# A zero fill moved from the sync queue to GpSimd, and two weight copies moved ahead on ScalarE, in a fused two-layer gated cross-attention kernel

## The chip, the cores and the metric

The kernel runs on one core of a Trainium2 chip, in one launch. The metric is the device time of a run in microseconds; lower is better. One further execution is taken by the hardware profiler. Its own time is compared with its span (first to last instruction) below.

## The reference, cut to what matters

Two layers, each an attention with a gate and a feed-forward part with a gate, work on `x` of shape 8 x 112 x 256 (896 rows). The parts that the change touches are the routed feed-forward of the first layer and the gated experts of the second.

```python
# layer 0 feed-forward: shared part plus top-2 of 12 experts
ys = geglu(xf @ Ws1 + bs1) @ Ws2 + bs2
top_val, top_idx = top_k((xf @ Wr + br) / 1.5, 2); top_w = softmax(top_val)
yE[e] = geglu(xf @ We1[e] + be1[e]) @ We2[e] + be2[e]
x = x + tanh(g_ffn[0]) * (ys + sum_k top_w[k] * yE[top_idx[k]])

# layer 1 feed-forward: 8 experts weighted by a softmax over distances
xe = einsum('ti,eir->ter', x, Vg); proj = einsum('ter,eir->tei', xe, Vg)
rw = softmax(-norm(x[:, None] - proj, axis=-1))
w  = rw where rw > 1/8 and in the top 2 (or the best one), divided by its sum
x = x + tanh(g_ffn[1]) * (x_n @ Wp.T + bp + sum_e w[e] * (x_n @ We[e].T + be[e]))
```

## The kernel before, in words

The work is six phases; each is one block in which every engine has an instruction list of its own. At the end of a block all engines meet, and the next block starts when the last of them has come. The phases that matter here:

- **route** (148 to 210 us of the profiled execution). TensorE does the shared feed-forward. VectorE finds, for each row, its two experts and a slot in a list sorted by expert, cut into tiles of 200 rows (`SLOT`); each expert has at least one tile. `m.first_tile` holds each expert's first tile, the total number of tiles (index `E0`) and how many of the at most 20 tiles are left unused plus one (index `E0 + 1`). GpSimd writes the rows to their slots in DRAM (`xg`) with 16 indirect DMAs. SyncE's queue loads the first tile (`load_slots`), and then writes zeros from the tile `m.none` over the unused result tiles of `y` in DRAM, in a register loop (L769). GpSimd set `m.none` to zero early in the phase (L777).
- **expert** (210 to 374 us). A hardware loop over six pairs of experts; TensorE multiplies one tile of 200 rows after the other with weights that are loaded two experts ahead: `w1` from ScalarE's queue (L248) once the expert two before it in the same buffer is done, `w2` from SyncE's (L257). VectorE copies a finished tile to `y_rows`, SyncE's queue stores it to `y` (`store`, L1019). After its last store SyncE reads `m.first_tile` once more and waits until the zero writes have landed (`hold` on `none_out`). GpSimd adds the shared result to `x` and then issues eight reads of the keys for the later attention (L1047), one for each tile that ScalarE has turned, and waits for them.
- **soft attention** (374 to 554 us). It begins with TensorE projecting the context of batches 2 to 7 (L278, L283), while GpSimd gathers the experts' rows with 16 indirect DMAs (L1289) once all stores of `y` have landed, and then sets `qd` to zero (L1291). VectorE adds the gathered rows (L1398) and normalises (L1411).
- **gated experts** (554 us to the end). The weights of the 8 experts lie in four pairs. For a product in split precision ScalarE copies the high part of a pair (`high_expert(q)`, L1825), GpSimd subtracts it to get the low part (L1797), and TensorE's `experts(q)` (L1966) waits for the low part. Then GpSimd splits the pretrained weights (L1788, L1790) and the biases (L1802 to L1805). Beside this runs the gate: squares of the rows (`norms`, ScalarE, L1829), copies of the summed products (`copy_sums`, L1821), the distances `r2` on VectorE (L1871, L1875), their root on ScalarE (L1838), an exponential (L1843, for which ScalarE loads another table at L1839), then a chain on VectorE with two steps on GpSimd (L1808, L1810) that ends in the weights `w64` (L1913). TensorE turns them and goes on.

Semaphores of a phase are cleared by GpSimd at the start of the phase after the next (`clear_spent`).

## Time and profile before

| | us |
|---|---|
| median of 3 runs | 624.36 |
| lowest, highest | 623.68, 627.64 |
| the profiled execution's own time | 625.41 |
| its span, first to last instruction | 623.5 |
| TensorE busy | 580.0 (93%) |
| VectorE, ScalarE, GpSimd busy | 353.5, 303.8, 109.8 |
| mean granted TensorE clock | 0.983 of full |

Of a profile's time 1.9 us lie outside the span. The difference between two executions of the same kernel is up to 4 us here, so a change of a few microseconds is near what these runs can tell.

### The profile page before, as it was taken

The numbers are of one execution on the slowest core, as the hardware profiler recorded it, in microseconds if no ns is written. First come the engines' busy times: TensorE is split into PE (matmuls) and PEld (weight loads), VectorE is DVE, ScalarE is ACT, GpSimd is POOL, SyncE is SP. The second block draws the span as 40 slices with busy tenths as digits, with TensorE's granted clock in tenths as the row PEclk, the third lists the DMA queues.
The fourth block names the chain that finished last, engine by engine and source line by source line (L and its number), as shares of the span: only waits on it lengthen the run. The fifth ranks groups of instructions, "written<-read, shape, count | busy, mean of one in ns | idle before, by whom it ended". The sixth has DMA issues, their size and how long they took to land. (4 is left out here: it accounts for less than half of the span.)

```text
span 623.5 us, 12872 instructions
## 1 busy us (share of the span) xinstructions
PE 580.0 (93%) x4267; PEld 470.5 (75%) x4268; DVE 353.5 (57%) x981; ACT 303.8 (49%) x760; POOL 109.8 (18%) x125
## 2 busy tenths in 40 slices
PE   3999999998999699999999989898999998897997
PEld 1567777776646699999999976556888887755775
DVE  3468777777452132222322223858888997646866
ACT  2688888873421022212222112449999998362200
POOL 2201010002035440000000006710000012035200
PEclk9999999999799899999999997999999999899999
DMA  8214442124694559678775515773889891010000
GB/s 224 70 46 128 149 111 60 25 76 152 219 314 139 183 146 273 213 243 268 248 244 187 184 28 158 256 222 110 161 153 166 147 204 68 1 53 2 15 23 23
DMA packets 62313, 88.73 MB, mean 142 GB/s; under 512 B 18175, under 2 KB 53064, under 8 KB 62264
## 3 DMA queue, kind: packets, MB, share of 16 engines
q1 hardware_dynamic: 50988, 57.53, 33.7%
q10 hardware_dynamic: 7756, 20.59, 10.7%
q0 software_dynamic: 3520, 9.99, 5.4%
q8 instruction: 27, 0.44, 0.3%
q14 instruction: 22, 0.18, 0.1%
HBM read 65.28 MB, written 19.74 MB: 136 GB/s over the span
## 5 line engine op out<-in xcount | busy, mean ns | idle before, releaser
L1121 PE MATMUL bank<-xgT,w 128*128 128x200 f32 x576 | 103.2, 336 | 4.7 <-issue 4.7
L1121 PEld LDWEIGHTS bank<-xgT,w 128*128 128x128 f32 x576 | 98.9, 193 | 5.1 <-issue 5.1
L1058 ACT ACTIVATE gel_e<-bank,b 128x200 f32<-128x200 f32 x72 | 26.9, 424 | 115.9 <-PE bank L1121 115.9
L1363 ACT ACTIVATE ys<-xn,least 112x375 f32<-112x375 f32 x128 | 76.5, 601 | 1.7 <-DVE least L1445 1.5
L1445 DVE CUSTOM_DVE_ANT_0 xn<-bank,bias 112x375 f32<-112x375 f32 x128 | 65.4, 544 | 12.9 <-PE bank L1583 11.6
L1590 PE MATMUL bank<-const,ys 112*125 112x112 f32 x384 | 61.8, 270 | 0.7 <-ACT pT L1353 0.7
L1590 PEld LDWEIGHTS bank<-const,ys 112*125 112x125 f32 x384 | 59.0, 188 | 2.9 <-ACT ys L1363 1.4
L566 DVE TENSOR_TENSOR attn<-attn,keep 125x448 f32<-125x448 f32 x96 | 53.6, 618 | 11.3 <-ACT attn L531 11.0
L1583 PE MATMUL bank<-ks,qd 128*112 128x376 f32 x128 | 53.6, 421 | 1.8 <-DVE qs L1418 1.3
L531 ACT ACTIVATE attn<-bank 125x448 f32<-125x448 f32 x96 | 45.3, 547 | 16.3 <-PE bank L667 16.1
L1131 PE MATMUL bank<-act_e,w 128*128 128x200 f32 x288 | 51.0, 334 | 0.0
L1085 DVE SCALAR_TENSOR_TENSOR act_e<-bank,b,gel_e 128x200 f32<-128x200 f32 x72 | 27.2, 420 | 39.1 <-ACT gel_e L1058 39.1
L667 PE MATMUL bank<-qd,ks 128*125 128x448 f32 x192 | 48.1, 386 | 0.8 <-DVE q L585 0.8
L1131 PEld LDWEIGHTS bank<-act_e,w 128*128 128x128 f32 x288 | 48.3, 190 | 0.0
L667 PEld LDWEIGHTS bank<-qd,ks 128*125 128x125 f32 x192 | 33.2, 185 | 9.1 <-issue 4.2
L1966 PE MATMUL bank<-weh,halves 128*112 128x512 f32 x128 | 36.3, 396 | 2.3 <-POOL wel L1797 2.0
L622 PE MATMUL bank<-ctxT,wk 128*128 128x375 f32 x64 | 24.0, 522 | 10.4 <-DMA ctxT<-in_ctxT 10.4
L1353 ACT ACTIVATE pT<-bank 125x336 f32<-125x336 f32 x72 | 31.5, 437 | 3.2 <-PE bank L1590 2.6
L1924 DVE SCALAR_TENSOR_TENSOR acc<-bank,w,acc 112x256 f32<-112x256 f32 x56 | 27.1, 484 | 8.5 <-PE bank L1966 7.0
L1090 DVE TENSOR_TENSOR y_turned<-bank,b 128x400 f32<-128x400 f32 x12 | 6.9, 575 | 43.4 <-PE bank L1131 43.4
L1076 DVE COPY y_rows<-bank 100x512 f32<-100x512 f32 x13 | 9.0, 691 | 39.6 <-PE bank L1107 39.6
L1452 DVE COPY pT<-bank 125x336 f32<-125x336 f32 x56 | 28.1, 502 | 2.1 <-PE bank L1590 2.1
(281 smaller groups left out, 979.9 us busy)
## 6 DMA issues: line engine op xcount, KB each, us to landing
w<-in_L_ffn_We ACTq DMA_DIRECT2D x10, 1536.0 KB, 9.4
w<-in_L_ffn_We SPq DMA_DIRECT2D x12, 768.0 KB, 7.0
ks<-keys SPq DMA_DIRECT2D x24, 375.0 KB, 6.7
ctxT<-in_ctxT SPq DMA_DIRECT2D x16, 375.0 KB, 4.1
keys<-halves SPq DMA_DIRECT2D x8, 750.0 KB, 6.2
xg<-zeros SPq DMA_DIRECT2D x11, 400.0 KB
qd<-queries SPq DMA_DIRECT2D x60, 56.0 KB, 7.2
w<-in_L_ffn_We SPq DMA_DIRECT2D x2, 1536.0 KB, 9.0
```

The lines of the kernel that those rows point to most:

```text
L531: act.activation(attn[:, c % AR, :, :], m.bank[c % 3][:KW, 0:4 * S].rearrange("p (j n) -> p j n", j=4), ACT.Silu, scale=SCALE).then_inc(si ...
L566: dve.tensor_tensor(slot, slot, spread_over(keep[:, u, t, :], 1, 4), ALU.mult).then_inc(attn_done, 1)
L667: mm = pe.matmul(m.bank[c % 3][:KW, 0:4 * S], ks[:, u, g, t * KW:(t + 1) * KW], qd[:, u, part, g, :, :], start=part == 0, stop=part == 1)
L1121: mm = pe.matmul(m.bank[2 * c + a][:, i * SLOT:(i + 1) * SLOT], m.w1[:, u, k, part * 128:(part + 1) * 128], m.xgT[:, k, :], start=k == 0, ...
L1131: mm = pe.matmul(m.bank[7][:, o * SLOT:(o + 1) * SLOT], m.w2[:, u, k, o * 128:(o + 1) * 128], act_e[:, k, :], start=k == 0 and o == 0, sto ...
L1353: act.activation(pT[:, h % TR, :, :], pTbank[n % 3][:KW, 0:KT * S].rearrange("p (t n) -> p t n", t=KT), ACT.Copy).then_inc(pTa_copied, 1)
L1363: act.activation(p[:, n % PR, :], sm[:, n % PR, :], ACT.Exp, bias=least[:, n % PR:n % PR + 1], scale=-1.0, accum_out=rsum[:, u, h:h + 1]). ...
L1445: dve.tensor_tensor_reduce(sm[:, n % PR, :], m.bank[n % 3][:S, 0:KEYS], bias[:, u, :], -SCALE, FAR, ALU.add, ALU.min, least[:, n % PR:n % ...
L1452: dve.tensor_copy(pT[:, h % TR, :, :], pTbank[n % 3][:KW, 0:KT * S].rearrange("p (t n) -> p t n", t=KT)).then_inc(pT_copied, 1)
L1583: pe.matmul(m.bank[n % 3][:S, 0:EVEN], qd[:, u, h, :], ks[:, u, h // 2, :], start=True, stop=True).then_inc(score_done, 1)
L1590: mm = pe.transpose(pTbank[n % 3][:KW, t * S:(t + 1) * S], p[:, n % PR, t * KW:(t + 1) * KW], m.ident[:S, :S])
L1966: mm = pe.matmul(ebank[i % 5][:S, :], xs[:, k, t * S:(t + 1) * S], ws[:, k, part(q)], start=n == 0, stop=n == 3 * KD - 1)
```

## The change

1. The tile of zeros and its semaphores move from the kernel's memory and the route phase to the expert phase. GpSimd sets it to zero there, after the zero of `y_turned`. The wait for the number of tiles (`tiles_done`) goes with them.
2. SyncE's loop of zero writes at the end of the route phase goes. GpSimd has the same loop in the expert phase, behind its eight key reads and the wait for them, and waits for its landing.
3. SyncE's second register read and its wait for the zero writes, behind the last store of the expert phase, go.
4. ScalarE's list in the gated phase: `high_expert(2)` comes before `norms(1)` and `copy_sums(1)` (it was behind them), and `high_expert(3)`, with its wait for the last weights, comes before the root and the table load (it was behind them).

```diff
@@ route_phase, sync
                 load_slots(sp, m, 0)
-                sp.wait_ge(none_done, 1)
-                sp.wait_ge(tiles_done, 1)
-                end = sp.value_load(m.first_tile[0:1, E0:E0 + 1], min_val=1, max_val=ET)
-                with sp.Fori(end, ET + 1) as j:
-                    sp.dma_start(m.y_d[bass.ds(j * SLOT + SLOT, SLOT), :].rearrange("(p a) n -> p (a n)", p=PIECE),
-                                 m.none[:]).then_inc(m.none_out, 16)
@@ route_phase, gpsimd
-                pool.memset(m.none[:], 0.0).then_inc(none_done, 1)
@@ route_phase, vector
-                dve.sem_inc(tiles_done, 1)
@@ expert_phase, sync
                 store(end, 0)
-                spare = sp.value_load(m.first_tile[0:1, E0 + 1:E0 + 2], min_val=1, max_val=ET + 1)
-                hold(sp, m.none_out, 16 * spare, m.passed)
@@ expert_phase, gpsimd
                 pool.memset(yT[:], 0.0).then_inc(yT_copied, 1)
+                pool.memset(none[:], 0.0).then_inc(none_done, 1)
...
                 pool.wait_ge(m.ks_first, 128)
+                pool.wait_ge(none_done, 1)
+                end = pool.value_load(m.first_tile[0:1, E0:E0 + 1], min_val=1, max_val=ET)
+                with pool.Fori(end, ET + 1) as j:
+                    pool.dma_start(m.y_d[bass.ds(j * SLOT + SLOT, SLOT), :].rearrange("(p a) n -> p (a n)", p=PIECE), none[:]).then_inc(none_out, 16)
+                spare = pool.value_load(m.first_tile[0:1, E0 + 1:E0 + 2], min_val=1, max_val=ET + 1)
+                pool.wait_ge(none_out, 16 * spare)
@@ gated_phase, scalar
                 copy_sums(0)
+                high_expert(2)
                 norms(1)
                 copy_sums(1)
-                high_expert(2)
+                act.wait_ge(we_in, 16)
+                high_expert(3)
                 act.wait_ge(r2_done, 1)
                 act.activation(res[:], r2[:], ACT.Sqrt).then_inc(res_done, 1)
                 act.activation(warm[:], norm2[:, 0:1], ACT.Exp, scale=0.0)
-                act.wait_ge(we_in, 16)
-                high_expert(3)
                 act.wait_ge(gap_done, 1)
```

## Rows read from the trace of the kernel before

**Rows 1.** The page's part 1: engine, busy us, share of the span, instructions.
```profile
PE 580.0 (93%) x4267; PEld 470.5 (75%) x4268; DVE 353.5 (57%) x981; ACT 303.8 (49%) x760; POOL 109.8 (18%) x125
```

**Rows 2.** The chain that ended last, in order of time: start, us, what.
```profile
566.27 0.53 ACT weh L1825
...
566.87 2.49 POOL wel L1797 x2
...
598.74 20.84 PE bank L1966 x90
```

**Rows 3.** The timeline of SyncE's queue, 200 us on: start, us, what, count.
```profile
200.56 0.33 SPq L952 DMA_DIRECT2D xg_rows<-xg  x1
202.07 7.67 SPq L769 DMA_DIRECT2D y<-no_rows  x9
```

**Rows 4.** The same timeline, 209.1 to 210.5 us.
```profile
208.86 0.88 SPq L769 DMA_DIRECT2D y<-no_rows  x1
210.38 0.55 SPq L264 DMA_DIRECT2D ctxT<-in_ctxT  x1
```

**Rows 5.** The timeline of all engines, 208.4 to 217 us (in brackets: idle before, releaser).
```profile
208.41 0.42 DVE L881 TENSOR_TENSOR ys<-bank,bs 112x256 f32<-112x256 f32 x1 [1.66 <-PE bank L941]
...
213.11 4.14 PE L1121 MATMUL bank<-xgT,w 128*128 128x200 f32 x13 [4.73 <-issue]
```

**Rows 6.** The timeline of all engines, 373 to 377 us.
```profile
372.38 0.69 DVE L1076 COPY y_rows<-bank 100x512 f32<-100x512 f32 x1 [0.83 <-PE bank L1107]
373.31 0.33 SPq L1019 DMA_DIRECT2D y<-y_rows  x1
...
376.78 1.02 POOL L1289 DMA_INDIRECT yg<-y,pos  x1 [60.47 <-DMA y<-y_rows]
```

**Rows 7.** TensorE's timeline, 372 to 425 us.
```profile
375.16 5.46 PE L278 MATMUL bank<-wv,ctxT 128*125 128x256 f32 x12 [2.92 <-PEq L1010]
...
382.98 2.75 PE L278 MATMUL bank<-wv,ctxT 128*125 128x256 f32 x12
...
400.07 0.73 PE L1548 MATMUL bank<-const,xn 112*128 112x112 f32 x4 [0.60 <-DVE xn L1411]
```

**Rows 8.** VectorE's timeline, 383 to 425 us.
```profile
395.75 4.90 DVE L1411 TENSOR_SCALAR xn<-x,mv,rstd 112x256 f32<-112x256 f32 x4
...
411.46 1.38 DVE L1411 TENSOR_SCALAR xn<-x,mv,rstd 112x256 f32<-112x256 f32 x4
```

**Rows 9.** GpSimd's timeline, 298 to 430 us.
```profile
315.72 0.59 POOL L1047 DMA_DIRECT2D ks<-keys  x1 [12.40 <-ACT xgT L970]
...
396.76 3.10 POOL L1291 MEMSET qd<- 128x3584 f32 x1
```

**Rows 10.** The DMA issues: out<-in, queue, count, KB each, median us to landing.
```profile
w<-in_L_ffn_We ACTq DMA_DIRECT2D x10, 1536.0 KB, 9.4
...
ks<-keys POOLq DMA_DIRECT2D x8, 375.0 KB, 8.9
```

**Rows 11.** The timeline of all engines, 328.9 to 345.5 us.
```profile
329.03 0.40 ACTq L248 DMA_DIRECT2D w<-in_L_ffn_We  x1
...
344.79 1.01 PE L1121 MATMUL bank<-xgT,w 128*128 128x200 f32 x5
```

**Rows 12.** The timeline of all engines, 535 to 600 us.
```profile
561.98 0.54 ACT L1821 ACTIVATE sums<-bank 128x448 f32<-128x448 f32 x1 [1.24 <-PE bank L1938]
...
567.22 0.24 ACT L1843 ACTIVATE ex<-gap 112x64 f32<-112x64 f32 x1
```

**Rows 13.** The timeline of all engines, 569.3 to 587 us.
```profile
568.25 1.16 DVE L1884 TENSOR_SCALAR over<-rw 112x64 f32<-112x64 f32 x1
...
569.41 0.73 PE L1966 MATMUL bank<-weh,halves 128*112 128x512 f32 x2 [2.01 <-POOL wel L1797]
...
572.75 0.22 DVE L1898 TENSOR_REDUCE cnt<-bank 112x1 f32<-112x64 f32 x1 [0.53 <-PE bank L1994]
...
574.19 0.23 DVE L1904 TENSOR_TENSOR fw<-rw_both,chosen 112x64 f32<-112x64 f32 x1 [0.71 <-POOL rw_both L1810]
```

More of the change, by code:

```diff
@@ L204, in build @@
         m.early_in = ctx.enter_context(nc.semaphore("we_early_in"))
-        m.none_out = ctx.enter_context(nc.semaphore("none_out"))
         m.shared_added = ctx.enter_context(nc.semaphore("shared_added"))
@@ L226, in build @@
                     m.b1 = sb("b1", [128, 2, 2 * HM + KD], F32, ex)
-                    m.none = sb("no_rows", [PIECE, 2 * D], F32, ex)
                     m.xg, m.xgT = sb("xg_rows", [PIECE, 2, D], F32, ex), sb("xgT", [128, KD, SLOT], F32, ex)
@@ L742, in route_phase @@
             ("logit_done", "gap_done", "ex_done", "both_done", "count_done", "pos_done"))
-        step, tiles_done, none_done = sem("route_step"), sem("tiles_done"), sem("none_done")
+        step = sem("route_step")
         h_done, gelu_done, act_done, y_done, y_copied = (sem(n) for n in
@@ L984, in expert_phase @@
         gel, act_e = sb("gel_e", [128, C, 2, SLOT]), sb("act_e", [128, HM, SLOT])
+        none = sb("no_rows", [PIECE, 2 * D])
+        none_done, none_out = sem("none_done"), sem("none_out")
         yT, y = sb("y_turned", [128, KD, SLOT]), sb("y_rows", [PIECE, 2, D])
```

## The prediction

> **What bounds the kernel now.** I read the page's busy times first. TensorE works 580.0 of 623.5 us [rows 1], so a change that adds or removes no matmul can only win time in which TensorE stands, or runs at its lower clock. That is 43 us in all. The reader should ask of every edit which gap of TensorE it shortens.
>
> The next view is the chain that ended last, in order of time. It is nothing but TensorE for its last 20.84 us, and before that it runs through a ScalarE copy of expert weights at 566.27 and GpSimd's two subtractions, 2.49 us [rows 2]: the stretch that edit 4 rearranges. The chain begins with the last block, so for the earlier blocks I read the timelines across their ends, where all engines meet. There TensorE stands 4.73 us at 208 to 213 [rows 5] and 2.92 us at 372 to 375 [rows 7]. At both ends the last instruction seen before the meeting is one of SyncE's queue, and these are the instructions that edits 2 and 3 take away. In the expert phase itself, between 213 and 372, TensorE has no gap until the last tile; work that runs beside it costs nothing.
>
> **The end of the route phase (edit 2).** SyncE issues nine zero writes from 202.07 on, spread over 7.67 us [rows 3]; the last holds the queue from 208.86 to 209.74, and SyncE's first instruction of the next block is at 210.38, 0.64 us later [rows 4]. Without the loop SyncE is through at 200.9 [rows 3]. The next engine to come is VectorE, whose last addition ends at 208.41 + 0.42 = 208.83 [rows 5]. With the same 0.64 us the next block starts at 209.47 in place of 210.38: 0.9 us earlier. TensorE's start at 213.11 [rows 5] follows the meeting by 2.73 us of its own reads and loop entry, which nothing here changes. If traffic of the zero writes had slowed these reads, a little more comes; if another engine, such as GpSimd with a wait that the trace doesn't show, comes late, less. Bounds 0.3 and 1.2, value 0.9.
>
> The zero of the tile no longer stands ahead of the 400 KB zeros for `xg`, which come 0.6 us earlier. Nobody waits for that: the first tile is turned long after the row scatter is over, in a stretch where TensorE is busy with the shared part. Value 0.
>
> **The end of the expert phase (edit 3).** The last store is issued from 373.31 to 373.64 [rows 6], and TensorE starts the next block at 375.16 [rows 7], 1.52 us later. If the meeting takes 0.64 us as above and TensorE starts 0.1 us behind it (it has no read of its own there), about 0.8 us are left for the second register read and the hold. The other measure of the same pair of steps is the time from the end of SyncE's issue at 200.56 + 0.33 = 200.89 to the first issue of the loop at 202.07, 1.18 us [rows 3], which holds a read, two waits and a loop entry. Value 0.9, bounds 0.5 and 1.2. VectorE is through at 373.07 [rows 6], so it isn't next; the store itself, 373.64, stays the last.
>
> What is late next: GpSimd's gather starts when the last store has landed, 376.78 [rows 6]. This does not move with the meeting. TensorE has six context projections to do beforehand, so it takes the 0.9 us; the gathered rows are needed only at 399. There ordering turns in favour of the change: the normalisation of the first four batches took 4.90 us for 4 instructions, where the second four took 1.38 [rows 8]. It ran beside GpSimd's 3.10 us memset of `qd` from 396.76 [rows 9] and, by the finish of both, waited for it. This start (395.75) hangs on ScalarE, which hangs on TensorE's projections; 0.9 us earlier, some three of its four instructions are done before the memset starts. TensorE waited 0.60 us for it [rows 7]. Value 0.5, bounds 0 and 0.8.
>
> **The fill on GpSimd (edits 1 and 2).** The last key read is issued at 315.72 [rows 9] and such reads land in 8.9 us [rows 10]: the loop starts near 325. Its price per write isn't shown; the nearest rows are the 0.59 us issue of a key read [rows 9] and SyncE's 7.67 / 9 = 0.85 us per write with the loop [rows 3]. At 1 to 1.5 us each it ends near 340, landed by 345, and the block ends at 374. For cover it has 49 us, so nine writes may cost up to 5 us each. Nothing is queued behind it on GpSimd but the meeting. Its 1.8 MB meet the weights: `w1` is issued at 329.03, lands in 9.4 us [rows 10], at 338.4, and is needed at 344.79 [rows 11], so 6.4 us are free, while 1.8 MB took 7.67 us when nothing else but reads of one tile ran. Shared fairly, half of that falls on the weights. Value 0, bounds 0 and +1. If the cover were gone, each us of lateness is a us of TensorE.
>
> **The gated phase (edit 4).** Now ScalarE is step by step laid out again, with durations as in the old order. `copy_sums(0)` at 558.60, pair 2 then takes 1.05 us, the four squares of `norms(1)` move from 559.04 to 560.1 and end at 561.8. `copy_sums(1)` started at 561.98 after 1.24 us of waiting for TensorE [rows 12]: it isn't moved, though only 0.2 us remain as cover. Were it late, TensorE's turning of the sums and everything behind it would be late by as much, at most 0.9 us.
>
> Pair 3 follows at 562.42, in the hole in which ScalarE waited for the distances; it held the exponential before, which ran at 567.22 [rows 12] though its input was there at 565.75. It can now run right behind the table load, at about 566.2: 1.0 us earlier. GpSimd subtracts pair 2 from 560.2 and pair 3 from 563.05 to 565.6, where it ended at 566.87 + 2.49 = 569.36 before [rows 2]: 3.8 us earlier, and its six weight and bias steps with it (to 569.5, where it was 573.3).
>
> For TensorE this removes the wait of 2.01 us at 569.41 [rows 13] and two smaller ones (0.64 for the pretrained weights, 0.15): its own work before it needs `w64` then ends near 572.9, where it was 576.0. For the gate: the comparison L1884 took 1.16 us, ending with GpSimd's subtraction [rows 13]. In the new order its inputs are there at 567.25, and GpSimd is in its last weight subtraction until 567.9. I let it wait for that: it ends at 568.05 in place of 569.41, 1.35 us earlier. The count L1898, at 572.75 after 0.53 us of waiting for TensorE [rows 13], then has its matmul in time: 1.9 us earlier, at 570.85. Lastly `fw`, which waited 0.71 us until GpSimd, busy with biases until 573.3, had multiplied the weights, at 574.19 [rows 13], needs GpSimd only from 570.9 on: 571.7, 2.5 us earlier. `w64` follows at 573.4, behind TensorE's 572.9, so the gate now is the later of the two and the gain is 2.5 us. From there on the pattern is the old one, shifted, and TensorE is gapless to the end. Bounds 1.5 (the copies of sums late, more blocking) and 3.1 (TensorE's own earliest).
>
> The trace shows L1884 at 1.16 us ending with GpSimd's instruction; the Trainium skill (SBUF — State Buffer, "SBUF: two separate sides") says the pair of ports that GpSimd and VectorE share is an exclusive lock, held for a whole instruction by whichever starts first, which a VectorE operation with two SBUF inputs needs too if GpSimd's reads. The trace agrees as far as L1884 goes. By that rule the small product ahead of it waits as well, and my 2.5 stands; without it L1884 could slip in between two subtractions, and the gate would win 3.1.
>
> **The sum.** 0.9 + 0.9 + 0.5 + 2.5 = 4.8 us. The profiled execution's 625.41 would become 620.6. It is 1.05 us above the median of the runs, and my number is for the median: 624.36 - 4.8 = 619.6.
>
> **The rivals.**
>
> *A. The clock stays up behind the second meeting, 616.9.* After the gap of 2.92 us the first twelve matmuls took 5.46 us, where twelve alike took 2.75 eight us later [rows 7]: half the rate, so TensorE's lower clock of 1.2 GHz. If 2.0 us of standing isn't enough for the fall, another 2.7 us are won. For it: at 569.41 TensorE had stood 2.01 us [rows 13], and its next two matmuls took 0.73, not the double. Against it: a shorter fall, worth 1 us or so back, or the same one, is as possible as none, since only the gap of 4.73 [rows 5] and this one of 2.92 show where a fall begins. At 213 the gap shrinks from 4.73 to 3.8, too long still. The Trainium skill (TensorE: Matmul & The Clock Gate, "What's actually happening") says that the clock goes by how busy the array has recently been; by that a shorter gap can only help. I give 0.27.
>
> *B. The ends of the blocks don't move, 621.5.* That SyncE was last is inferred; if GpSimd's or ScalarE's unseen waits end within 0.2 us of it, and the gated phase gives 2.5 with 0.3 for the rest, 624.36 - 2.8 = 621.5. For it: none of the meetings' arrivals is in the trace. Against it: queue and start lie 0.64 us apart, with no room for another. 0.18.
>
> *C. The fill delays the experts, slower, 627.5.* One mechanism: GpSimd's loop writes cost so much beside the expert weights that the loop isn't landed when the block could end, at 374. At 6 us each, with 2 us to land, it is over at 325 + 54 + 2 = 381, and TensorE starts 7 us late; less the gains of 3.9 elsewhere that is 624.36 + 3.1 = 627.5. From 5.7 us each on (325 + 51 + 2 = 378) it outweighs those gains. For it: no row shows GpSimd issuing a plain write from a register address. Against it: 0.59 us for a bigger read. 0.04.
>
> *D. The gated phase gives nothing, because one of its two strands stays,* such as the second copy of sums late and the gate blocked more by GpSimd: 624.36 - 2.3 = 622.1. 0.08.
>
> **How the numbers follow.** The forecast 619.6 has 0.43, its own range 618.3 to 620.8; A 0.27, B 0.18, C 0.04, D 0.08. The low end lies in A (616.9, less 0.7 for the larger bounds), the high end in D: 616.2 to 622.3. About 1% is what a measurement of this kernel can tell from no change, and the line is 618.1. Faster by over 1%: A nearly whole (0.25) and the lower fifth of the forecast (0.09), 0.34. Slower by over 1%: 0.03, from C. Within: 0.63.
>
> **What the profile after would show.** Step 1: SyncE silent from 201 to the next block, whose first instruction comes 0.6 us behind VectorE's last, and TensorE's gap near 3.8 us. Step 2: from the last store's issue to TensorE's start 0.6 to 0.8 us, the gap near 2.0. Step 3: the first four L1411 in under 3 us. Step 4: nine `no_rows` writes on GpSimd from about 325, over by 345, no gap of TensorE between. Step 5: no wait of L1966 for `wel`, the second `copy_sums` not later relative to the block's start, L1843 at 11.8 us after that start (it was 12.9), `w64` 2.5 us earlier. I would be wrong if GpSimd's list is longer than I think, if the clock falls at another place, or if ScalarE's 0.2 us of cover is gone.

## The result, and the profile after

The changed kernel takes 616.33 us, median of 4 runs (615.76 to 619.5), where the kernel before takes 624.03 in its 4 runs: the ratio is 0.988, with a 95% interval of 0.985 to 0.992. The forecast was 619.6, its range 616.2 to 622.3. So the time lies at the low end of the range, outside the forecast's own band (618.3 to 620.8) and next to the 616.9 of rival A. The profiled execution takes 616.89 with a span of 615.2, 8.3 us less than before, where I had worked out 4.8. In the experiments below, three executions that lie over 1.5% above the fastest of their kernel (gate_only 746.52, fill_only 676.29, the kernel before 628.88) are left out of medians and ratios.

The busy times of the page, after, against [rows 1]: TensorE does the same 4267 instructions in 3.4 us less, and GpSimd has nine instructions more.

```profile
PE 576.6 (94%) x4267; PEld 469.6 (76%) x4268; DVE 349.6 (57%) x981; ACT 303.7 (49%) x760; POOL 114.1 (19%) x134
```

**Meeting 1, end of the route phase.** The timeline of all engines of the changed kernel; [rows 4, 5] answer to it.

```profile
209.58 0.42 DVE L871 TENSOR_TENSOR ys<-bank,bs 112x256 f32<-112x256 f32 x1 [1.66 <-PE bank L931]
210.41 0.89 SPq L262 DMA_DIRECT2D ctxT<-in_ctxT  x2
...
212.26 2.97 PE L1118 MATMUL bank<-xgT,w 128*128 128x200 f32 x16 [2.72 <-issue]
```

SyncE's queue is silent from 201.9 to 210.41, and its first instruction comes 0.41 us behind VectorE's last (before: 1.55). TensorE follows SyncE by 1.85 us (before: 2.73), and its gap is 2.72 us, where it was 4.73. The first 16 matmuls take 2.97 us for 16, where 13 took 4.14: here TensorE's clock did not fall.

**Meeting 2, end of the expert phase.** The same view there; [rows 6, 7] answer.

```profile
369.85 0.69 DVE L1073 COPY y_rows<-bank 100x512 f32<-100x512 f32 x1 [0.83 <-PE bank L1104]
370.79 0.33 SPq L1011 DMA_DIRECT2D y<-y_rows  x1
371.77 4.20 PE L276 MATMUL bank<-wv,ctxT 128*125 128x256 f32 x12 [2.06 <-PEq L1002]
374.27 1.00 POOL L1286 DMA_INDIRECT yg<-y,pos  x1 [43.20 <-DMA y<-y_rows]
```

From the last copy's end to TensorE's start it is now 1.23 us (before 2.09), and from the end of the last store's issue 0.65 (1.52). The twelve projections take 4.20 us in place of 5.46; at full clock they take 2.75 [rows 7], so the fall is still there, and shorter. The normalisation, of [rows 8], on VectorE's timeline:

```profile
391.11 1.41 DVE L1408 TENSOR_SCALAR xn<-x,mv,rstd 112x256 f32<-112x256 f32 x4
```

**The fill.** GpSimd's timeline, the first and the last of nine writes, 0.85 us apart each, over at 331.07:

```profile
323.67 0.59 POOL L1044 DMA_DIRECT2D y<-no_rows  x1 [9.89 <-issue]
...
330.52 0.55 POOL L1044 DMA_DIRECT2D y<-no_rows  x1 [0.31 <-issue]
```

The window 325 to 338 (length, busy time of PE, PEld, DVE, ACT, POOL, clock, DMA share, GB/s): TensorE is busy in all of its 13 us beside 295 GB/s of traffic; it was 245 GB/s in the same window before.

```profile
325.00:338.00 13.00, 13.00 (x83) 12.93 (x81) 3.45 (x8) 2.74 (x7) 3.96 (x8) 1.00 0.89 295
```

**The gated phase** starts at 548.51 here, 5.86 us earlier than before. ScalarE, GpSimd, VectorE and TensorE in turn; [rows 2, 12, 13] answer.

```profile
553.20 1.14 ACT L1822 ACTIVATE weh<-xT 128x512 fp32r<-128x512 f32 x2
...
556.13 0.55 ACT L1818 ACTIVATE sums<-bank 128x448 f32<-128x448 f32 x1 [0.20 <-PE bank L1935]
556.57 1.14 ACT L1822 ACTIVATE weh<-we_last 128x512 fp32r<-128x512 f32 x2
...
560.33 0.24 ACT L1840 ACTIVATE ex<-gap 112x64 f32<-112x64 f32 x1
```

```profile
548.51 0.30 POOL L1789 MEMSET bb<- 64x256 f32 x1 [35.63 <-POOLq L1231]
...
557.27 2.54 POOL L1794 TENSOR_TENSOR wel<-we_last,weh 128x512 fp32r<-128x512 f32 x2 [0.42 <-ACT weh L1822]
...
561.39 0.74 POOL L1787 TENSOR_TENSOR wpl<-wp,wph 128x256 fp32r<-128x256 f32 x1
```

```profile
561.43 0.75 DVE L1881 TENSOR_SCALAR over<-rw 112x64 f32<-112x64 f32 x1
...
564.82 0.22 DVE L1895 TENSOR_REDUCE cnt<-bank 112x1 f32<-112x64 f32 x1
...
565.88 0.23 DVE L1901 TENSOR_TENSOR fw<-rw_both,chosen 112x64 f32<-112x64 f32 x1 [0.34 <-POOL rw_both L1807]
...
567.36 0.31 DVE L1910 TENSOR_TENSOR w<-w 112x144 fp32r<-112x144 f32 x1
```

```profile
567.73 0.57 PE L1981 MATMUL bank<-const,w 112*64 112x112 f32 x4 [0.54 <-DVE w L1910]
```

The second copy of sums starts after a wait of 0.20 us (1.24 before), so it was not delayed. `w64` is begun at 567.36, 18.85 us after GpSimd's first instruction of the block; before, 575.68 - 554.37 = 21.31. That is 2.46 us won. TensorE's waits for `wel` and `wpl` are gone, and behind the second copy of sums its only one over half a microsecond is 0.54 us for `w64`.

**Where the 8.3 us came from**, taken between marks that both traces have:

| stretch | before | after | gain |
|---|---|---|---|
| start to route phase | 147.98 | 147.44 | 0.54 |
| route phase to VectorE's last addition | 60.85 | 62.56 | -1.71 |
| from there to TensorE's start in the expert phase | 4.28 | 2.26 | 2.02 |
| expert phase to the last copy's end | 159.96 | 158.28 | 1.68 |
| from there to TensorE's start in the next phase | 2.09 | 1.23 | 0.86 |
| to the query projection | 26.69 | 25.00 | 1.69 |
| query to scores, scores to gated phase | 152.52 | 151.74 | 0.78 |
| gated phase to `w64` | 21.31 | 18.85 | 2.46 |
| `w64` to the end | 47.86 | 47.83 | 0.03 |

The two meetings (2.02 and 0.86) and the gated phase (2.46) are 5.3 us, and they are scheduling. The clock accounts for most of the rest. In the route phase TensorE ran at its lower level for 10.2 us here and 6.8 us before, in the expert phase for none here and 3.4 before; at half the rate 3.4 us cost 1.7, and the two rows, -1.71 and 1.68, cancel. The 1.69 us to the query projection are 1.26 of the first twelve projections, whose fall is 3.4 us long in place of 6.8, and 0.58 behind the last projection, where the normalisation is through earlier (below), less 0.14 of a longer wait for the context (0.66 for 0.52). The 0.78 us up to the gated phase go with the place of a fall of 3.4 us, at 534 before and at 419 here: of the 14 traces of this document six of the seven with a fall at 527 to 536 took 152.4 to 153.3 us in that stretch, the seventh and the seven others 151.6 to 152.1. The 0.54 at the start lies ahead of everything that the change touches: this stretch took 147.4 to 149.3 us in the 14 traces.

### The profile page after: what moved, and what is told of

It is laid out like the page before. It is cut to its first block and busy times, and to the rows that moved or that the text cites. A ratio compares the mean times of both kernels' runs of the same rounds, so it can differ in the third digit from the quotient of the medians.

```text
span 615.2 us, 12872 instructions
## 1 busy us (share of the span) xinstructions
PE 576.6 (94%) x4267; PEld 469.6 (76%) x4268; DVE 349.6 (57%) x981; ACT 303.7 (49%) x760; POOL 114.1 (19%) x134
## 5 line engine op out<-in xcount | busy, mean ns | idle before, releaser
L1118 PE MATMUL bank<-xgT,w 128*128 128x200 f32 x576 | 101.5, 333 | 2.7 <-issue 2.7
L1118 PEld LDWEIGHTS bank<-xgT,w 128*128 128x128 f32 x576 | 97.2, 190 | 3.1 <-issue 3.1
L1442 DVE CUSTOM_DVE_ANT_0 xn<-bank,bias 112x375 f32<-112x375 f32 x128 | 65.6, 545 | 13.0 <-PE bank L1580 11.8
L1587 PE MATMUL bank<-const,ys 112*125 112x112 f32 x384 | 62.6, 273 | 0.0
L1587 PEld LDWEIGHTS bank<-const,ys 112*125 112x125 f32 x384 | 60.7, 192 | 1.4 <-issue 0.3
```

The lines of the kernel that those rows point to most:

```text
L1118: mm = pe.matmul(m.bank[2 * c + a][:, i * SLOT:(i + 1) * SLOT], m.w1[:, u, k, part * 128:(part + 1) * 128], m.xgT[:, k, :], start=k == 0, ...
L1442: dve.tensor_tensor_reduce(sm[:, n % PR, :], m.bank[n % 3][:S, 0:KEYS], bias[:, u, :], -SCALE, FAR, ALU.add, ALU.min, least[:, n % PR:n % ...
L1587: mm = pe.transpose(pTbank[n % 3][:KW, t * S:(t + 1) * S], p[:, n % PR, t * KW:(t + 1) * KW], m.ident[:S, :S])
```

## Experiments

Each ratio is against runs of the kernel before on the same chip, taken beside it, with its 95% interval. "V to S" is the time from VectorE's last addition to SyncE's first instruction of the expert phase, "S to T" from there to TensorE's first matmul, "gate" that from GpSimd's first instruction of the gated block to the start of `w64`.

### One half at a time: gate_only, fill_only

The kernel before with edit 4 alone:

```diff
                 copy_sums(0)
+                high_expert(2)
                 norms(1)
                 copy_sums(1)
-                high_expert(2)
+                act.wait_ge(we_in, 16)
+                high_expert(3)
                 act.wait_ge(r2_done, 1)
```

> The kernel before with edit 4 alone (the order of ScalarE's list in the gated phase). Theory: the gated phase is bound by the gate's chain and GpSimd's subtractions and doesn't care when it starts, so from the block's first instruction to w64 it takes 18.9 us as in the changed kernel (21.3 before), the two meetings stay as before (TensorE gaps of 4.73 and 2.92 us), and the time falls by 2.5 us. Rival: part of the 2.5 us is a clock that happened to hold in the changed kernel; then the stretch stays over 20 us, or the time falls by under 1 us.

Measured: 622.85 us (11 runs), 0.9955 [0.9927, 0.9983], against 625.32 (34 runs). The gate takes 18.85 us, as in the changed kernel. GpSimd's first and VectorE's `w64`, from the timeline of all engines:

```profile
556.62 0.30 POOL L1792 MEMSET bb<- 64x256 f32 x1 [36.36 <-POOLq L1234]
...
575.47 0.31 DVE L1913 TENSOR_TENSOR w<-w 112x144 fp32r<-112x144 f32 x1
```

The other half is edits 1 to 3, the changed kernel with ScalarE's list of before:

```diff
                 copy_sums(0)
-                high_expert(2)
                 norms(1)
                 copy_sums(1)
-                act.wait_ge(we_in, 16)
-                high_expert(3)
+                high_expert(2)
```

> The kernel before with edits 1 to 3 alone (the zero fill and its waits). Theory: all that the changed kernel won ahead of its last block, 5.85 us of span, is here, give or take the clock: TensorE's gaps at the two meetings are 2.7 and 2.1 us, the first matmuls behind the first meeting run at full clock, and the time falls by 5 to 6 us. Rival: the gaps shrink by 0.9 us each as SyncE's queue is shorter, and everything beyond was luck of the clock: the time falls by 2 to 3 us.

Measured: 620.09 (11 runs), 0.9938 [0.9908, 0.9968]. V to S is 0.41, S to T 1.81, the gap 2.68:

```profile
209.58 0.42 DVE L871 TENSOR_TENSOR ys<-bank,bs 112x256 f32<-112x256 f32 x1 [1.66 <-PE bank L931]
210.41 0.89 SPq L262 DMA_DIRECT2D ctxT<-in_ctxT  x2
...
212.22 2.97 PE L1118 MATMUL bank<-xgT,w 128*128 128x200 f32 x16 [2.68 <-issue]
```

The two halves save 2.5 and 5.2 us at the median, 7.7 together; the product of their ratios, 0.989, is that of the whole, 0.988, within what the intervals can tell. They touch different phases, and nothing here speaks against their simply adding.

### The two copies apart: pair2_only, pair3_only

```diff
# pair2_only
                 copy_sums(0)
+                high_expert(2)
                 norms(1)
                 copy_sums(1)
-                high_expert(2)
```

> The kernel before with only the copy of pair 2 moved, ahead of the second half of the squares; pair 3 stays behind the root and the table load. Theory (the strand that ends last is GpSimd's subtraction of pair 3, which hangs on ScalarE's copy of pair 3): GpSimd starts pair 3 as before, the comparison and the bias steps stay where they were, so from the block's start to w64 21.3 us, and the time falls by 0 to 0.3 us. Rival (the two moves each bring their half): 1.2 us of the 2.5.

```diff
# pair3_only
                 high_expert(2)
+                act.wait_ge(we_in, 16)
+                high_expert(3)
                 act.wait_ge(r2_done, 1)
...
-                act.wait_ge(we_in, 16)
-                high_expert(3)
                 act.wait_ge(gap_done, 1)
```

> The kernel before with only pair 3 moved: copies of the sums, pair 2, pair 3, then the root. Theory (GpSimd's serial list is the bound): the root is 0.1 us late, GpSimd subtracts pair 2 and then pair 3 without a pause and ends 1.25 us earlier than before, the exponential comes 1 us earlier, and w64 comes 20.0 us behind the block's start in place of 21.3: the time falls by 1.2 us. Rival (only the exponential's place matters): the whole 2.5 us come from this move.

Measured: pair2_only 623.91, 0.9986 [0.9953, 1.0018], gate 20.63 us, so 0.68 won; pair3_only 624.58, 1.0007 [0.9974, 1.004], gate 20.23, 1.08 won. For pair 3 alone I had expected 1.3. Apart they make 1.76 and together 2.46. The timing alone can't tell either from the kernel before; the marks in the trace can.

With pair 2 alone, GpSimd has it subtracted by 557.4, then stands 3.48 us until pair 3 is copied (GpSimd's timeline, then VectorE's):

```profile
560.88 2.51 POOL L1797 TENSOR_TENSOR wel<-we_last,weh 128x512 fp32r<-128x512 f32 x2 [3.48 <-ACT weh L1825]
```

```profile
558.28 0.20 DVE L1875 TENSOR_SCALAR r<-r 112x64 f32<-112x64 f32 x1
```

The whole 0.68 is this clamp of the distances: 0.20 us, with GpSimd idle, where it took 0.87 before, beside GpSimd's subtraction. I had expected nothing from this half. The exponential still waits behind pair 3. With pair 3 alone, the exponential comes early, but GpSimd's subtractions then cover the product after it, and GpSimd's multiplication of the weights waits behind its biases (VectorE's timeline):

```profile
566.39 1.28 DVE L1883 TENSOR_TENSOR rw<-ex,rinv 112x64 f32<-112x64 f32 x1
...
572.56 0.23 DVE L1904 TENSOR_TENSOR fw<-rw_both,chosen 112x64 f32<-112x64 f32 x1 [0.79 <-POOL rw_both L1810]
```

The product took 0.24 before; 1.28 here ends at 567.67, with GpSimd's two subtractions (565.08 + 2.52 = 567.60). In the changed kernel GpSimd is 2.5 us further by then, and the product takes 0.30. The rule that I had weighed, the exclusive lock on the shared ports (the Trainium skill, SBUF — State Buffer, "SBUF: two separate sides"), agrees with this row: an operation with two SBUF inputs waits too.

### The wait apart from the fill: wait_only, fill_early

wait_only leaves the fill on SyncE and moves only its awaiting to GpSimd:

```diff
                 store(end, 0)
-                spare = sp.value_load(m.first_tile[0:1, E0 + 1:E0 + 2], min_val=1, max_val=ET + 1)
-                hold(sp, m.none_out, 16 * spare, m.passed)
@@ expert_phase, gpsimd
                 pool.wait_ge(m.ks_first, 128)
+                spare = pool.value_load(m.first_tile[0:1, E0 + 1:E0 + 2], min_val=1, max_val=ET + 1)
+                pool.wait_ge(m.none_out, 16 * spare)
```

> The kernel before with only edit 3: SyncE keeps the loop of zero writes in the route phase, but the second register read and the wait for them go to GpSimd's list of the expert phase. Theory: the second meeting alone gets shorter (TensorE's gap 2.1 us in place of 2.92), the first stays at 4.7 us, the normalisation of the first four batches slips ahead of the memset, and the time falls by 1.4 us, up to 2.7 if the clock falls for a shorter stretch. Rival: the second meeting moved because the first one did; then the gap stays at 2.9 us.

Measured: 623.43, 0.9964 [0.9936, 0.9993]. The last copy to TensorE's start takes 1.22 us, as in the changed kernel, so edit 3 alone gives that 0.86. TensorE's timeline:

```profile
376.26 2.83 PE L278 MATMUL bank<-wv,ctxT 128*125 128x256 f32 x12 [2.05 <-PEq L1010]
...
390.73 2.79 PE L283 MATMUL bank<-ctxT,wk 128*128 128x375 f32 x8 [1.41 <-DVE halves L310]
```

In this execution the clock did not fall behind the meeting, and a new wait appeared: VectorE stood 3.72 us for gathered rows and TensorE 1.41 for VectorE. VectorE takes the gathered rows in the order of its list, ahead of the `halves` that TensorE needs. From the last copy's end to the query projection it took 25.58 us; pair2_only, with the long meeting and no fall, took 25.03. So where the clock holds, the gather seems to set this stretch, and the shorter meeting is worth nothing; this rests on one trace of each. Where the clock falls for the same 6.8 us behind both, the 0.86 counts: 27.9 us in fill_early (next run), 28.7 to 29.1 in the three with the long meeting (before, gate_only, pair3_only).

fill_early is wait_only with the zero writes ahead of the wait for the row scatter, still on SyncE:

```diff
-                sp.wait_ge(scattered, 16 * 2 * B)
-                load_slots(sp, m, 0)
                 sp.wait_ge(none_done, 1)
...
                                  m.none[:]).then_inc(m.none_out, 16)
+                sp.wait_ge(scattered, 16 * 2 * B)
+                load_slots(sp, m, 0)
```

> As the run before, and SyncE's loop of zero writes stands ahead of its wait for the row scatter, at about 181 us, where SyncE is idle. No zero write is then in flight or in the queue at the first meeting. Theory: what costs at the first meeting is the lateness of SyncE and the traffic of its writes, wherever else they are done, so TensorE's gap there is 2.7 us as in the changed kernel and the time falls by 4 to 5 us; if the writes slow the row scatter beside them, part of it is lost. Rival: the fill had to leave the route phase altogether (its descriptors or its traffic disturb the shared part or the scatter): the route phase is longer by over 1 us and the time falls by under 2 us.

Measured: 626.44, 1.0006 [0.9973, 1.0039]: nothing gained, so the rival that I had written down came true. Meeting 1 was as short as in the changed kernel (0.42 and 1.84). But the issues of the nine writes, beside the row scatter, took 16.43 us where they took 7.67 [rows 3], the scatter's writes landed 5.6 us after their issue at the median where it was 3.5, and the first tile came late. SyncE's timeline, then TensorE's:

```profile
180.99 16.43 SPq L767 DMA_DIRECT2D y<-no_rows  x9
204.25 0.31 SPq L952 DMA_DIRECT2D xg_rows<-xg  x1
```

```profile
207.14 0.56 PE L961 MATMUL bank<-const,xg_rows 100*128 100x100 f32 x4 [1.10 <-DMA xg_rows<-xg]
...
373.24 5.45 PE L278 MATMUL bank<-wv,ctxT 128*125 128x256 f32 x12 [2.05 <-PEq L1010]
```

TensorE waited 1.10 us for the tile, and in this execution the clock fell behind both meetings, although the gaps were those of the changed kernel. The 1.10 us and the clock take back what the meeting gives in the trace; that the median of ten runs is lost the same way is argued, not shown.

This run also answers what moved the normalisation of [rows 8]. Its meeting is the short one, its clock fell for 6.8 us as before, and VectorE's timeline and TensorE's show the collision again:

```profile
394.17 4.80 DVE L1411 TENSOR_SCALAR xn<-x,mv,rstd 112x256 f32<-112x256 f32 x4
```

```profile
399.02 0.41 PE L1548 MATMUL bank<-const,xn 112*128 112x112 f32 x2 [0.47 <-DVE xn L1411]
```

Three of the four instructions were through before GpSimd's memset of `qd` began at 395.71, just as I had worked out for an earlier meeting, but the fourth took 3.8 us and ended with the memset, and the time from the last projection to the query stayed at 2.6 us. In pair2_only, with the long meeting and no fall, the four took 1.38 us:

```profile
392.06 1.38 DVE L1411 TENSOR_SCALAR xn<-x,mv,rstd 112x256 f32<-112x256 f32 x4
```

Over all 14 traces it is 4.8 to 4.9 us in the four whose clock fell for 6.8 us behind meeting 2 (before, gate_only, pair3_only, fill_early), and 1.4 to 1.5 in the ten others. So the clock decides this term, and not the length of the meeting.

### Why meeting 1 gave twice what I said: traffic, late_small, late_seven

The gain of 2.02 has two parts: SyncE less late (1.55 to 0.41) and TensorE's entry, the time from SyncE's first instruction to TensorE's first matmul, shorter (2.73 to 1.85). The second I had put at nothing. Rivals: it comes from the zero writes in flight, or from SyncE's lateness itself. All three are the changed kernel with something behind `load_slots`:

```diff
# traffic: three writes of 1 MB in flight, none awaited before GpSimd's wait for the keys
                 load_slots(sp, m, 0)
+                for c in range(3):
+                    sp.dma_start(m.extra_d[c], m.ws1[:].rearrange("p k n -> p (k n)")).then_inc(m.extra_out, 16)
# late_small (n = 4) and late_seven (n = 7): small writes in a row, each awaited
+                for c in range(n):
+                    sp.dma_start(m.extra_d[c:c + 1, :], zeros[0:1, 0:D]).then_inc(m.extra_out, 16)
+                    sp.wait_ge(m.extra_out, 16 * c + 16)
```

> The changed kernel, and SyncE issues three writes of 1 MB to a DRAM tensor that nobody reads, right behind its load of the first tile, so that its queue is free at 203 us but writes are in flight at the first meeting. Theory (writes in flight slow what TensorE needs to enter the expert block): SyncE's first instruction of that block stays 0.4 us behind VectorE's last, and TensorE's first matmul comes 2.7 us behind SyncE's in place of 1.85, so a gap of 3.6 us. Rival (only the lateness of SyncE's queue counts): the gap stays at 2.7 us.

> The changed kernel, and SyncE issues four writes of 1 KB, each waited for, behind its load of the first tile, so that its list ends at 210 to 212 us with next to no traffic. Theory: SyncE is the last to come, so the block starts late by as much as it is late, and TensorE's first matmul comes 1.85 us behind SyncE's first instruction as without traffic. If the gap grows beyond 4 us the clock falls behind it and costs another 1.7 us. Rival (the entry of TensorE is slow whenever SyncE is the last): 2.7 us behind SyncE's first instruction.

> As the run with four small writes, which were over before VectorE's last addition, but with seven of them at 1.55 us each, so that SyncE is busy until about 212.5 us with next to no traffic. Theory: the block starts as late as SyncE is, and TensorE's first matmul follows SyncE's first instruction by 1.85 us as without traffic; the rest of the 2.2 to 2.7 us of the kernel before is traffic. Rival: TensorE's entry is slower whenever SyncE is the last to come (2.2 us or more). The gap of about 5 us makes the clock fall behind it, and the first 16 matmuls take over 4 us.

Measured: traffic 619.32, 0.9917 [0.9881, 0.9952]; late_small 617.37, 0.9874 [0.9813, 0.9934]; late_seven 619.54, 0.9918 [0.9889, 0.9947]. The timeline of all engines of traffic, then its window 209 to 213:

```profile
208.17 0.42 DVE L875 TENSOR_TENSOR ys<-bank,bs 112x256 f32<-112x256 f32 x1 [1.66 <-PE bank L935]
209.01 0.92 SPq L264 DMA_DIRECT2D ctxT<-in_ctxT  x2
...
211.19 3.31 PE L1123 MATMUL bank<-xgT,w 128*128 128x200 f32 x11 [3.06 <-issue]
```

```profile
209.00:213.00 4.00, 1.80 (x8) 1.81 (x9) 0.00 (x0) 0.00 (x0) 2.64 (x4) 0.87 0.93 308
```

and the timeline of late_seven:

```profile
208.32 0.42 DVE L876 TENSOR_TENSOR ys<-bank,bs 112x256 f32<-112x256 f32 x1 [1.66 <-PE bank L936]
210.97 0.93 SPq L264 DMA_DIRECT2D ctxT<-in_ctxT  x2
...
212.78 3.75 PE L1123 MATMUL bank<-xgT,w 128*128 128x200 f32 x12 [4.50 <-issue]
```

| | V to S | S to T |
|---|---|---|
| zero writes in flight: before, gate_only, pair2_only, pair3_only, wait_only | 1.46 to 2.75 | 2.23 to 2.73 |
| no writes in flight: after, fill_only, fill_early, late_small, fill_triple, after_again | 0.41 or 0.42 | 1.81 to 1.85 |
| traffic (308 GB/s in the window) | 0.42 | 2.18 |
| late_seven (late queue, nothing in flight) | 2.23 | 1.81 |

This separates them. A late SyncE moves the meeting (late_seven: 2.23 us behind VectorE, the gap back at 4.50), which also answers rival B: the meeting does follow SyncE. But it leaves the entry at 1.81. Traffic leaves the meeting in place and lengthens the entry to 2.18, 0.35 more than without it and less than the 2.7 that I had expected. late_small told nothing: its four writes were over before VectorE was through, where I had expected its list to end at 210 to 212. The size stays in part open. Four of the five kernels with zero writes in flight entered in 2.23 to 2.31 us, at 267 to 290 GB/s over the entry, and the traffic run in 2.18 at 302; the 2.73 of the profiled execution before, at 303 GB/s, stands alone, and what made its last 0.4 us isn't shown.

### How far the cover goes: fill_triple

```diff
                 with pool.Fori(end, ET + 1) as j:
                      pool.dma_start(m.y_d[bass.ds(j * SLOT + SLOT, SLOT), :].rearrange("(p a) n -> p (a n)", p=PIECE), none[:]).then_inc(none_out, 16)
+                    for c in range(2):
+                        pool.dma_start(m.extra_d[c][bass.ds(j * SLOT + SLOT, SLOT), :].rearrange("(p a) n -> p (a n)", p=PIECE), none[:]).then_inc(none_out, 16)
...
-                pool.wait_ge(none_out, 16 * spare)
+                pool.wait_ge(none_out, 48 * spare)
```

> The changed kernel with three times the fill: GpSimd's loop writes each tile of zeros also to two DRAM tensors that nobody reads, 27 writes of 200 KB. Theory (the fill's cover is large, what ends it is bandwidth and not GpSimd's issue): the 27 issues take 23 us at 0.85 us each and are over by 348, ahead of the meeting; 3.1 MB more per 13 us on top of 236 GB/s are more than the most that a stretch here has moved (363 GB/s), so some expert weights come late and TensorE gets gaps of up to 5 us in all. Rival (one issue on GpSimd gets dearer when several are in flight, the loop reaches the meeting): the gap at the second meeting grows by several us.

Measured: 623.95, 0.9989 [0.9964, 1.0013], and 617.23 for the changed kernel itself beside it: 18 writes more cost 6.7 us. GpSimd issued its 27 in 17.5 us and was through at 340.5, long before the end of the block, so it is not the issue. It is the bandwidth (TensorE's timeline, then the window 338 to 351):

```profile
345.57 5.26 PE L1121 MATMUL bank<-xgT,w 128*128 128x200 f32 x16 [4.37 <-issue]
```

```profile
338.00:351.00 13.00, 8.63 (x39) 8.28 (x39) 0.57 (x1) 0.75 (x2) 2.15 (x4) 0.74 1.00 345
```

All DMA engines are busy, the expert weights come late (a `w2` issued at 329.64 landed at 345.06, 15.4 us later, where the one of the changed kernel took 10.4), TensorE stands 4.37 us and starts 0.5 us behind that landing, and then it runs below full clock.

### The changed kernel once more, and TensorE kept busy: after_again, keep_busy

after_again is the changed kernel as it is. keep_busy adds eight matmuls with no use at both ends of the expert phase:

```diff
             def _(pe):
+                def idle_work(n):
+                    for _ in range(n):
+                        pe.matmul(m.bank[0][:, 0:SLOT], m.ident, m.xT[:, 0, 0:SLOT], start=True, stop=True)
+                idle_work(8)
                 pe.sem_inc(y_done, 1)
...
                 turn_back(pe.value_load(m.first_tile[0:1, E0:E0 + 1], min_val=1, max_val=ET))
+                idle_work(8)
```

> The changed kernel again, profiled once more. Theory: DVE's last addition to TensorE's first matmul 2.26 us, the second meeting 1.23 us and the gate 18.85 us are fixed to 0.1 us, and what varies is the clock alone: each fall of 3.4 us costs about 1.6 us where TensorE is dense. Rival: the stretches themselves vary, and the account of the difference between before and after isn't to be trusted.

> The changed kernel, and TensorE does eight matmuls of 200 columns whose result nobody reads at the start of the expert block, ahead of its register reads, and eight behind its last transposes of that block. Theory (the clock falls behind a meeting because TensorE stands, and each fall costs 1.3 to 2.7 us): the standing stretches get shorter by 1.4 us each, the clock stays up behind both meetings, and the median is 1 to 2 us below the changed kernel's. Rival (behind the second meeting the gather of the experts' rows is the bound anyway, and the clock falls no less often): the same as the changed kernel, or the extra matmuls delay the meetings by up to 1 us.

Measured: after_again 617.23 (615.77 to 618.95, 6 runs), 0.9877 [0.9848, 0.9907]; keep_busy 616.19 (614.82 to 617.08, 5 runs), 0.9856 [0.9823, 0.9888]. TensorE's timeline of after_again, then of keep_busy:

```profile
210.58 4.65 PE L1118 MATMUL bank<-xgT,w 128*128 128x200 f32 x16 [2.69 <-issue]
```

```profile
209.80 2.95 PE L1099 MATMUL bank<-xT,const 128*128 128x200 f32 x16 [0.79 <-PEq L747]
212.58 2.87 PE L1122 MATMUL bank<-xgT,w 128*128 128x200 f32 x16
...
373.10 2.83 PE L276 MATMUL bank<-wv,ctxT 128*125 128x256 f32 x12 [0.46 <-PEq L1002]
```

The marks of after_again are those of the first execution: 2.22 us from VectorE's last addition to TensorE (2.26), 1.23 at meeting 2 (1.23), 18.86 for the gate (18.85). The clock differs: behind the same gap at meeting 1 (2.69 and 2.72) it fell in this execution and did not fall in the first. Filled gaps of 0.79 and 0.46 us did not fall at either meeting. But the filler itself (8 matmuls show as 16 records, 2.9 us) makes TensorE come 0.8 us later at meeting 1 and 1.1 us later at meeting 2, which eats most of it: 1.0 us at the median, with intervals that overlap. keep_busy is the fastest kernel measured here, and not shown to be faster than the change.

## Why the prediction was right, and where it was off

**What bounds.** Right: every gain but the 0.54 us at the start lies at a place where TensorE stood or ran slowly.

**The number.** The sum was 4.8 us and the median fell by 7.7. That 616.33 still lies in the range, by 0.1 us, is owed to rival A's low end and to the clock, and not to the sum; the parts follow.

**Meeting 1 (0.9 said, bounds 0.3 and 1.2, 2.02 measured).** The mechanism is right: SyncE's last write held up the meeting (fill_only; late_seven brings the gap back). The term was too small twice. "With the same 0.64 us the next block starts" took SyncE's distance to its own last write for that of any last comer; behind VectorE it is 0.41, which is 0.24 more. And "its own reads and loop entry, which nothing here changes" failed: TensorE's entry took 1.85 us in place of 2.73. The table above shows some 0.4 us of that as the price of the writes in flight; the other 0.4 to 0.5 is seen only in the one trace of the kernel before. I had named that possibility and gave it 0.3. Against the five traces with zero writes in flight, in which VectorE's last addition to TensorE's start took 3.70 to 4.98 us, the 2.22 to 2.27 of the six with none are a gain of 1.4 to 2.8.

**Meeting 2 (0.9 said, 0.86 measured).** Right in size (wait_only has it by itself), and the 0.65 us from store to TensorE, the same in all nine traces with that meeting and no filler, lies in the 0.6 to 0.8 expected. What I missed is a condition: "the gathered rows are needed only at 399" left out that VectorE takes them earlier, between the `halves`. In the one trace of wait_only, where the clock held, that made TensorE wait 1.41 us; where the clock fell, the 0.86 counted.

**The normalisation (0.5 said, about 0.6 measured, and that by luck).** Four instructions took 1.41 us, where under 3 was expected, and from the last projection to the query it is 2.00 us in place of 2.58. But the 0.9 us of the meeting, from which I took the term, don't give it: with them alone and the old fall of the clock (fill_early) the four took 4.80 us and nothing was won, and without them and with no fall (pair2_only) they took 1.38. I let three of four instructions pass ahead of the memset and overlooked that the fourth then waits for all of it. The shorter fall of the clock moved this start ahead of the memset; the term belongs to rival A.

**The fill (0 said, 0 measured).** It began at 323.67 (325 said), was issued by 331, and no gap of TensorE appeared. Rival C, 6 us per write, falls: 0.85 us. Its real condition is another one than I priced: not the issue but bandwidth, which fill_triple shows at three times the bytes.

**The zeros for `xg` earlier (0 said).** No row shows an effect.

**The gated phase (2.5 said, 2.46 measured).** gate_only has it alone. ScalarE's exponential starts 11.8 us behind the block's start, as worked out; the cover of the second copy of sums is 0.20 us; the comparison (L1881 here) ends with GpSimd's last weight subtraction, 13.67 us behind the block's start, where I had 568.05 - 554.37 = 13.68; the count has its matmul; `fw` starts within 0.1 us of where I put it, though 0.34 us of that is a wait for GpSimd. The small product ahead of the comparison, which I had waiting as well, took 0.30 us for 0.24. Rival D falls. The two copies depend on each other, as their layout together implied.

**The clock.** The sum was 4.8, of which the meetings and the gated phase were 4.3; these three measured 5.3 in the trace, and most of the other 3.0 of the 8.3 us are the clock, with the normalisation in it. Rival A said that it would stay up behind meeting 2: it fell for 3.4 us in place of 6.8, half of A. But "at 213 the gap shrinks from 4.73 to 3.8, too long still" was wrong twice: it shrank to 2.72, and behind that the clock held. In 14 traces it fell behind each of the seven gaps of 3.06 us or more at meeting 1, and behind three of the six of about 2.7. So a part of the gain is a matter of chance in each execution. The median of the runs, 7.7 us lower (8.1 for after_again's six runs against the 19 beside them, 617.23 and 625.34), holds such chances too. An estimate from these 25 runs, each with its span and mean granted clock: span times the share of the clock that was not granted is 10.4 us on average before and 7.9 after, and the mean span fell by 7.8, so up to 2.5 us of that are clock.

## What to carry to other kernels

A queue's last loop in front of a meeting of all engines costs more than its lateness: with its writes still in flight TensorE entered the next block later too (a register read and a loop entry; which of them is slowed isn't shown). So move such writes to where only bandwidth is asked for, and count the bytes there, not the issues. Steps of two engines that share ports should be laid out together, with each small operation placed against the other's long ones: half of a reordering may be worth a quarter of it. A few operations that only just slip ahead of a long one on a shared port win nothing if the last of them doesn't. And when a gap of TensorE gets shorter, look at the matmuls behind it: the clock can give as much as the gap, though not in every execution.

## What the runs showed of the hardware

- **The entry into a block depends on DMA traffic.** From SyncE's first instruction to TensorE's first matmul, which has a register read and a loop entry in it: 1.81 to 1.85 us with nothing of SyncE's in flight (65 to 130 GB/s in the entry where it was read), 2.18 with three writes of 1 MB (302 GB/s), 2.23 to 2.31 with the zero writes (267 to 290), and 2.73 in one execution (303).
- **The same gap doesn't always end in the same clock.** Gaps of 2.68 to 2.72 us at meeting 1 left the clock up three times and brought it to the lower of its two levels, 1.2 GHz, three times; at meeting 2, of the four gaps of 2.91 to 2.92 us, pair2_only's was followed by no fall and three others by one of 6.8 us.
- **The route phase's length goes by its time at the lower clock**: up to VectorE's last addition it takes 59.3 us with 3.4 us of it (gate_only, fill_triple), 60.7 to 60.9 with 6.8 (nine traces, before among them), 62.4 to 62.6 with 10.2 (after, wait_only), with the same matmuls; fill_early, with 6.8, has its wait of 1.10 us besides and took 62.2. What decides how long the fall is isn't shown. The profiled execution of the changed kernel had the longest of these, so its gain elsewhere was larger than 8.3.
- **A memset on GpSimd can hold up VectorE's normalisation.** One `TENSOR_SCALAR` of 112x256 took 3.8 to 3.9 us beside GpSimd's memset of 3.10 us, and 0.40 without it: in four traces of 14, and each time they ended together to 0.2 us.
- **GpSimd issues plain writes from a register loop at 0.85 us each**, 0.55 to 0.59 of it the issue; with three per turn of the loop it is 0.65 us per write.
